# Where in a body's order the maxima, an output cast, a first tap and the weight casts stand, in a fused attention and expert layer

### What is the reference?

```python
# cut to what matters; x and ctx are [16, 256, 256], 16 heads of 16, 4 key/value heads, 8 experts
def layer(x, ctx, query_mask, kv_mask, ...):
    n = layernorm(x)
    Q, K = rope(heads(n @ w_q)), rope(heads(ctx @ w_k))       # K, V repeated for 4 heads each
    V = heads(ctx @ w_v)
    scores = Q @ K.T / sqrt(16)
    scores = where(kv_mask & query_mask, scores, finfo.min)
    x = x + softmax(scores) @ V @ w_out
    n = layernorm(x)
    xc = silu(causal_depthwise_conv3(n) @ pw_w.T + pw_b)
    x1 = n + xc
    logits = x1 @ router_w.T + router_b
    rw = softmax over the top 2 of the 8 logits, 0 elsewhere
    ye = silu(x1 @ expert_w[e].T + expert_b[e])               # all 8 experts
    moe = (sum_e rw[e] * ye[e]) @ out_w.T + out_b
    h = rmsnorm(x1 + moe) * norm_w
    ff = gelu(h @ down_w.T + down_b) @ up_w.T + up_b
    return x + h + ff
```

### What was edited?

TensorE does scores 1 ahead of expert chunk 1, and scores 4 ahead of expert chunk 4. VectorE takes maximum 1 ahead of `onT_lo`. ScalarE copies z and does the first tap ahead of the activation of expert chunk 5. In body -1 ScalarE casts block 1's transposes (`first_hi`) ahead of the weights, and VectorE computes the remainders of all late weights in the middle of body 0, not at the ends of bodies -1 and 0. The layer-norm statistics of block 0 come ahead of the mask steps, some of which come later, and three constants of GpSimd are set after the first reciprocal deviation.

```diff
@@ -398,12 +398,14 @@
             const(g.memset(up_late[HID:P], 0.0), 4)
             const(g.memset(v_aug, 0.0), 5)
             const(g.memset(mx_t, 0.0), 6)
-            const(g.memset(k_stack[MASK_ROW:ST_ROWS], 1.0), 7)
-            const(g.memset(ones_b, 1.0), 8)
-            const(g.memset(bias_rows, 0.0), 9)
-            const(g.memset(z, 0.0), 10)
-            const(g.memset(v_aug[:, :, :, :, DH:DH + 1], 1.0), 11)
+            const(g.memset(ones_b, 1.0), 7)
+            const(g.memset(v_aug[:, :, :, :, DH:DH + 1], 1.0), 8)
             pool.wait_ge(S["id_ready"], 3)
+
+            def later_consts():
+                const(g.memset(k_stack[MASK_ROW:ST_ROWS], 1.0), 9)
+                const(g.memset(bias_rows, 0.0), 10)
+                const(g.memset(z, 0.0), 11)
 
             def ln1_scale(n):
 
@@ -425,6 +427,8 @@
                 m1, m2, n = b - 1, b - 2, b + 1
                 if isinstance(b, int) and b == -1:
                     ln1_scale(0)
+                    pool.wait_ge(S["ln1_rstd"], 1)
+                    later_consts()
                 if Fr:
 
                     wait(pool, "rope_k_step", 3 * n + 3)
@@ -597,7 +601,7 @@
                         s.activation(xn2[:, q], x1[:, o, q], ACT.Identity, bias=shift2[:, q:q + 1],
                                      scale=rstd2[:, q:q + 1]).then_inc(S["xn2_ready"], 1)
                 if M2:
-                    for e in range(3, 6):
+                    for e in range(3, 5):
                         ys_chunk(b, e)
                 if M1:
                     wait(act, "x2T_mm", m1 + 1)
@@ -615,6 +619,7 @@
                         s.activation(cv[:, k], g_bank[0][:, k * T:(k + 1) * T], ACT.Identity, scale=conv_w[:, k, 2:3],
                                      bias=conv_b[:, k:k + 1]).then_inc(S["tap_ready"], 1)
                 if M2:
+                    ys_chunk(b, 5)
                     ys_chunk(b, 6)
                 if M1:
                     wait(act, "conv_step", 4 * m1 + 4)
@@ -646,41 +651,41 @@
                     wait(act, "dn_mm", m2)
                     wait(act, "hT_lo_ready", m2)
                     copy(flat(cT_hi), e_bank[1], "cT_hi_ready")
+                if M1:
+                    wait(act, "u_ready", m1 + 1)
+                    wait(act, "ow_mm", m1 - 1)
+                    copy(flat(u_hi[:, o]), flat(u), "u_hi_ready")
...
+                if live(b + 2):
+                    first_hi(b + 2)
                 if isinstance(b, int) and b == -1:
 
                     act.wait_ge(S["w_in"], 16 * (len(W_SIZES) - 2))
                     copy(w_hi[:, EARLY:MIDDLE], w_late[:, 0:MIDDLE - EARLY], "w_hi_ready")
                     act.wait_ge(S["wx_in"], 16)
                     copy(w_hi[:, MIDDLE:], w_late[:, MIDDLE - EARLY:], "wx_hi_ready")
-                if M1:
-                    wait(act, "u_ready", m1 + 1)
-                    wait(act, "ow_mm", m1 - 1)
-                    copy(flat(u_hi[:, o]), flat(u), "u_hi_ready")
...
-                if live(b + 2):
-                    first_hi(b + 2)
                 if A:
                     wait(act, "pv_mm", 4 * b + 4)
                     wait(act, "oT_mm", 2 * b)
@@ -711,17 +716,6 @@
                 ins.then_inc(S[name], 1)
                 dve.wait_ge(S[name], value)
 
-
-            dve.wait_ge(S["mask_in"], 48)
-            v.tensor_copy(key_m, key_m8).then_inc(S["mask_step"], 1)
-            v.tensor_copy(qry_m, qry_m8).then_inc(S["mask_step"], 1)
-            link(v.tensor_copy(tok_m.rearrange("p b q -> p (b q)"), tok_m8), "mask_step", 3)
-            link(v.tensor_reduce(any_key, key_m, axis=AX.X, op=ALU.max), "mask_step", 4)
-            link(v.tensor_scalar(key_pen, key_m, -1.0, -MASKED, ALU.add, ALU.mult), "mask_step", 5)
-            v.tensor_scalar(key_row, key_pen, any_key, None, ALU.mult).then_inc(S["mask_ready"], 1)
-            v.tensor_scalar(alive_row, qry_m, any_key, None, ALU.mult).then_inc(S["mask_ready"], 1)
-            dve.wait_ge(S["id_ready"], 1)
-            link(v.tensor_scalar(any_diag, ident[0:B, 0:B], any_key, None, ALU.mult), "mask_step", 6)
 
             def alive():
                 dve.wait_ge(S["any_mm"], 1)
@@ -789,6 +783,20 @@
                 for q in range(NT):
                     v.tensor_scalar(xn[:, q], xin[:, h, q], mv1[:, q, 0:1], rstd1[:, q:q + 1], ALU.subtract,
                                     ALU.mult).then_inc(S["xn_ready"], 1)
+
+            ln1_stats(0, 0)
+            dve.wait_ge(S["mask_in"], 48)
+            link(v.tensor_copy(key_m, key_m8), "mask_step", 1)
+            link(v.tensor_reduce(any_key, key_m, axis=AX.X, op=ALU.max), "mask_step", 2)
+            dve.wait_ge(S["id_ready"], 1)
+            link(v.tensor_scalar(any_diag, ident[0:B, 0:B], any_key, None, ALU.mult), "mask_step", 3)
+            link(v.tensor_copy(tok_m.rearrange("p b q -> p (b q)"), tok_m8), "mask_step", 4)
+
+            def mask_rows():
+                v.tensor_copy(qry_m, qry_m8).then_inc(S["mask_step"], 1)
+                link(v.tensor_scalar(key_pen, key_m, -1.0, -MASKED, ALU.add, ALU.mult), "mask_step", 6)
+                v.tensor_scalar(key_row, key_pen, any_key, None, ALU.mult).then_inc(S["mask_ready"], 1)
+                v.tensor_scalar(alive_row, qry_m, any_key, None, ALU.mult).then_inc(S["mask_ready"], 1)
 
             def rope_k_part(n, o):
                 if isinstance(n, int) and n == 0:
@@ -818,8 +826,8 @@
                 M1, M2, M3 = live(b - 1), live(b - 2), live(b - 3)
                 m1, m2, m3, n = b - 1, b - 2, b - 3, b + 1
                 if isinstance(b, int) and b == -1:
-                    ln1_stats(0, 0)
                     alive()
+                    mask_rows()
                     ln1_apply(0, 0)
                     lo_part(xT_lo, g_bank[0], xT_hi, "xT_hi_ready", 0, "xT_lo_ready")
                 if Fr:
@@ -848,11 +856,10 @@
                     v.tensor_tensor(flat(y), e_bank[1], flat(hx), ALU.add).then_inc(S["y_ready"], 1)
                 if A:
                     maxima(b, 0)
+                    maxima(b, 1)
                 if M1:
                     wait(dve, "att_mm", m1)
                     lo_part(onT_lo, g_bank[0], onT_hi, "onT_hi_ready", m1, "onT_lo_ready")
-                if A:
-                    maxima(b, 1)
                 if M1:
 
                     wait(dve, "att_mm", m1 + 1)
@@ -914,6 +921,13 @@
                     lo_part(u_lo[:, o], flat(u), u_hi[:, o], "u_hi_ready", m1, "u_lo_ready")
                 if L1:
                     ln1_stats(b + 2, p)
+                if isinstance(b, int) and b == 0:
+                    dve.wait_ge(S["w_hi_ready"], 1)
+                    v.tensor_tensor(w_lo[:, EARLY:MIDDLE], w_late[:, 0:MIDDLE - EARLY],
+                                    w_hi[:, EARLY:MIDDLE].bitcast(F32), ALU.subtract).then_inc(S["w_lo_ready"], 1)
+                    dve.wait_ge(S["wx_hi_ready"], 1)
+                    v.tensor_tensor(w_lo[:, MIDDLE:], w_late[:, MIDDLE - EARLY:],
+                                    w_hi[:, MIDDLE:].bitcast(F32), ALU.subtract).then_inc(S["wx_lo_ready"], 1)
                 if M2:
                     wait(dve, "rstd3_ready", m2 + 1)
                     wait(dve, "hT_mm", m2)
@@ -944,14 +958,6 @@
                 if L1:
                     wait(dve, "q_mm", b + 2)
                     lo_part(xT_lo, g_bank[0], xT_hi, "xT_hi_ready", b + 2, "xT_lo_ready")
-                if isinstance(b, int) and b == -1:
-                    dve.wait_ge(S["w_hi_ready"], 1)
-                    v.tensor_tensor(w_lo[:, EARLY:MIDDLE], w_late[:, 0:MIDDLE - EARLY],
-                                    w_hi[:, EARLY:MIDDLE].bitcast(F32), ALU.subtract).then_inc(S["w_lo_ready"], 1)
-                if isinstance(b, int) and b == 0:
-                    dve.wait_ge(S["wx_hi_ready"], 1)
-                    v.tensor_tensor(w_lo[:, MIDDLE:], w_late[:, MIDDLE - EARLY:],
-                                    w_hi[:, MIDDLE:].bitcast(F32), ALU.subtract).then_inc(S["wx_lo_ready"], 1)
 
             pipeline(dve, body)
 
@@ -960,7 +966,7 @@
         def _(pe):
             t = nc.tensor
 
-            pe.wait_ge(S["mask_step"], 6)
+            pe.wait_ge(S["mask_step"], 3)
             pe.wait_ge(S["const_ready"], 4)
             t.matmul(e_bank[0][:, 0:B], ones_f[0:B, :], any_diag, start=True, stop=True).then_inc(S["any_mm"], 1)
             pe.wait_ge(S["ident_cast"], 2)
@@ -1125,10 +1131,10 @@
                     if Fr:
                         wait(pe, "xT_lo_ready", n + 1)
                     transposes(g_bank[0], on, "onT_mm")
+                if A:
+                    scores(b, p, 1)
                 if M2:
                     experts(b, p, 1)
-                if A:
-                    scores(b, p, 1)
                 if M1:
                     if isinstance(b, int) and b == 1:
                         pe.wait_ge(S["w_lo_ready"], 1)
@@ -1147,10 +1153,9 @@
                     experts(b, p, 3)
                 if A:
                     scores(b, p, 3)
```

(8 more changed lines are left out.)

### What did one profiled run look like?

The page is one execution under the profiler, slowest core; times in us unless marked ns, Lnnn a source line. Parts: engine busy times, 40 slices in busy tenths (PEclk is TensorE's granted clock), DMA queues, the critical chain, the costliest instruction groups (busy, mean ns, idle before and its releaser), DMA issues.

```text
span 820.1 us, 13783 instructions
## 1 busy us (share of the span) xinstructions
PE 684.5 (83%) x4226; PEld 473.2 (58%) x4226; DVE 501.2 (61%) x1060; ACT 456.7 (56%) x727; POOL 260.1 (32%) x435
## 2 busy tenths in 40 slices
PE   2466689999989898989899898989898998978684
PEld 2323446565747575766666575657666664746453
DVE  6356548475766667585757575775857574653431
ACT  1333365756566665657575656556575756565432
POOL 4221142424234252424242432524242424122301
PEclk9558599999999999999999999999999999999885
DMA  5650313131221202131313122121313030000000
GB/s 177 131 99 15 55 35 54 36 66 36 49 54 38 64 26 44 45 54 34 66 34 63 38 42 59 29 43 42 54 34 66 9 65 11 27 2 14 0 14 13
DMA packets 48802, 37.63 MB, mean 46 GB/s; under 512 B 7840, under 2 KB 39744, under 8 KB 48640
## 3 DMA queue, kind: packets, MB, share of 16 engines
q1 hardware_dynamic: 47408, 36.56, 20.9%
q10 hardware_dynamic: 1360, 0.66, 0.5%
HBM read 16.98 MB, written 4.21 MB: 26 GB/s over the span
## 4 chain that ended last, share of the span: by engine, by line
PE 46%; issue 16%; DVE 13%; POOL 11%; ACT 10%; SPq 1%; ACTq 1%; DMA 1%; POOLq 1%; DVEq 0%
PE e L972 8%; PE e L974 7%; PE e L973 7%; DVE mx L753 5%; PE sc L1007 4%; PE e L977 4%; PE g L1039 3%; ACT work L533 3%; DVE work L894 2%; POOL work L504 2%; PE g L972 2%; POOL hot L495 2%; PE sc L1024 2%; PE g L974 2%; PE g L973 2%
## 5 line engine op out<-in xcount | busy, mean ns | idle before, releaser
L753 DVE TENSOR_REDUCE mx<-sc 128x4 f32<-128x1024 f32 x128 | 153.1, 1219 | 19.8 <-PE sc L1007 19.6
L526 ACT ACTIVATE work<-e 128x512 f32<-128x512 f32 x128 | 74.5, 594 | 106.7 <-PE e L977 106.7
L533 ACT ACTIVATE work<-sc 128x1024 f32<-128x1024 f32 x128 | 124.3, 1028 | 7.4 <-PE sc L1024 6.9
L972 PE MATMUL e<-w_hi,u_hi 128*128 128x512 f32 x256 | 112.6, 440 | 0.0
L1007 PE MATMUL sc<-k_stack,q_stack 97*128 97x256 bf16 x512 | 79.6, 286 | 35.9 <-DVE mx L753 35.7
L974 PE MATMUL e<-w_hi,u_lo 128*128 128x512 f32 x256 | 103.1, 403 | 0.0
L973 PE MATMUL e<-w_lo,u_hi 128*128 128x512 f32 x256 | 102.0, 398 | 0.0
L769 DVE SCALAR_TENSOR_TENSOR work<-work,rw 128x256 f32<-128x256 f32 x224 | 93.9, 483 | 12.7 <-ACT work L526 7.1
L1024 PE MATMUL sc<-q_stack,k_stack 99*128 99x512 bf16 x256 | 72.5, 397 | 23.5 <-ACT work L533 13.6
L1007 PEld LDWEIGHTS sc<-k_stack,q_stack 97*128 97x128 bf16 x512 | 49.8, 102 | 57.1 <-DVE mx L753 43.3
L1039 PE MATMUL g<-work,v_aug 128*32 128x512 f32 x512 | 70.3, 621 | 2.9 <-ACT work L533 2.8
(11 more groups left out here) (178 smaller groups left out, 1581.6 us busy)
## 6 DMA issues: line engine op xcount, KB each, us to landing
q_stack<-qk_t SPq DMA_DIRECT2D x186, 64.0 KB
xin<-in_x_tok SPq DMA_DIRECT2D x16, 256.0 KB, 3.0
ctxin<-in_ctx_T SPq DMA_DIRECT2D x16, 256.0 KB, 3.2
xres<-in_x_tok SPq DMA_DIRECT2D x16, 256.0 KB, 3.9
out_y<-work SPq DMA_DIRECT2D x16, 256.0 KB, 2.0
k_stack<-qk_t SPq DMA_DIRECT2D x96, 32.0 KB
work<-in_w_experts SPq DMA_DIRECT2D x1, 2048.0 KB, 9.4
rope_q<-in_rope_q SPq DMA_DIRECT2D x1, 512.0 KB, 3.5
```

Of the source, the lines that this page charges most:

```text
L526: s.activation(ys[:, e % 4].rearrange("p a d -> p (a d)"), e_bank[e % 2], ACT.Silu).then_inc(S["ys_ready"], 1)
L533: s.activation(probs[:, r % 2, 2 * (c % 2):2 * (c % 2) + 2].rearrange("p g n -> p (g n)"), sc[c % 2], ACT.Exp).then_inc(S["exp_ready"], 1)
L753: v.tensor_reduce(mx[:, q, R * g:R * g + R], sc[(c + 1) % 2].rearrange("p (r n) -> p r n", r=R), axis=AX.X, op=ALU.max).then_inc(S["max_re ...
L972: t.matmul(dst, l_hi, r_hi, start=start, stop=False)
```

### How fast was the old version?

| | before |
|---|---|
| time, median of 3 runs | 825.7 us (820.98 to 827.12) |
| the profiled execution, time / span | 821.88 us / 820.1 us |
| mean granted TensorE clock | 0.937 |
| busy: TensorE, VectorE, ScalarE, GpSimd | 83%, 61%, 56%, 32% of the span |
| chain that ended last | PE 46%, issue 16%, DVE 13%, POOL 11%, ACT 10% |
| a body in the middle | 431.0 to 475.6 us: PE busy 40.33, DVE 30.07, ACT 27.80, POOL 15.78 us |

### Did it help?

Faster: a run takes 3.3% less time than it did.

| | before | after |
|---|---|---|
| median | 825.59 us (4 runs, 820.98 to 827.12) | 797.64 us (4 runs, 796.43 to 798.62) |
| profiled execution, time / span | 821.88 / 820.1 us | 796.43 / 794.6 us |
| mean granted clock | 0.937 | 0.941 |
| TensorE busy | 83% | 86% |

The ratio is 0.9667, 95% interval 0.964 to 0.9694: 28 us off, where 20 were forecast. The medians differ by 28 us and the two profiled executions by 25.5: the profiled execution of the kernel before was 3.7 us faster than its median.

What follows compares the result with a forecast made beforehand. The prediction took VectorE's and ScalarE's chain, not TensorE's work, to bound the loop body. It summed 11 + 4.5 + 4 + 1 to about 20 us off and predicted 807 us, range 800 to 818.

Steps and rivals of the forecast that it cites:

- four terms: Savings summed over the kernel: 11 us in the loop, 4.5 and 4 at the start, 1 from earlier layer-norm statistics.
- Which engines bound a body: Loop body: VectorE's and ScalarE's chain of z, tap, convolution, maxima and maximum transposes; TensorE waits 2.03 us before scores 7.
- The net of 0.8 us a body, 11 us over 14 bodies: Loop bodies with experts and scores: the reordering saves 0.8 us each, 11 us over 14.
- The price of maximum 1: Loop body: `onT_lo` behind maximum 1 comes 0.8 us later, holding the projection up 0.5 us, absorbed by TensorE's 2.03 us.
- the way to the other side that the forecast named: `onT_lo`'s delay passes undiminished to the convolution, and moved remainders collide with first-body queries; slower by over 1% had chance 0.03.
- the 835 us: Whole kernel's time on the other side: 0.5 us a body lost eats the early gain, about 835 us.
- 4.5 us for the casts: Start: moving ScalarE's 5.43 us of weight casts from ahead of block 1's cast gives about 4.5 us.
- 4 us for the remainders: Start: moving 4.42 us of expert-weight remainders from ahead of body 1 into VectorE's 11.94 us idle stretch gives some 4 us.
- 1 us for the statistics: Start: earlier layer-norm statistics may give 1 us more, since later steps there wait for DMA.

### Why the direction was right and the size wrong

The measured time fell by 28 us, from 825.6 to 797.6; the forecast was 20, in a range that ended at 800 (its four terms add up to 20.5, and the 807 us it ended in is 18.7 below 825.7). **The main cause is one step in ScalarE's list:** the copy of z and the first tap of the convolution came ahead of the activation of expert chunk 5. With that alone the kernel took 804.8 us for 826.1, ratio 0.9739. The new start alone took 820.8, ratio 0.9927. The product of the two is 0.9668, the whole change's is 0.9667. The other order edits (scores 1 and 4, maximum 1) took 1.4 us off the tap's median, which is within the intervals.

- *Which engines bound a body.* Forecast: not TensorE's work but the chain of tap, convolution, maxima 5 to 7, because TensorE stood still for 2.03 us ahead of scores 7. Right: with the tap alone ahead, VectorE's 0.83 us of idle before the convolution was gone and a body in the middle fell from about 44.6 to 43.7 us.
- *The net of 0.8 us a body, 11 us over 14 bodies.* This is the step that failed: the loop's edits alone gave 22.7 us. It was too small in two ways. First, the bodies fell by 1.2 us (44.5 to 44.8 became 43.3 to 43.6), 17 us over 14; the tap alone gave 0.95 of that, and the other 0.2 came with the rest, in which VectorE's idle time of 0.80 us ahead of maximum 4 was gone. Second, the sum had no term for the clock. In the trace before, three of the 14 full bodies had a mean granted clock of 0.96, the two in the middle taking 45.5 and 45.9 us for 44.6; after, none had. That is about 3 us between these two traces. Of the 22.7 us in the medians some 6 are more than the bodies' own 17, and the low clock is the likeliest holder of that rest: in 14 of 16 executions of the kernel before on one chip the time went with the mean granted clock, from 821.6 us at 0.939 to 827.3 us at 0.923 (the other two took 826.7 and 827.7 us at 0.937 and 0.950; on another chip the two went together less closely). With seven matmuls in TensorE's wait and no other change the kernel before was 3.0 us faster (ratio 0.9947, 0.9924 to 0.9969), and in its trace one body of 14 was at 0.96 for three, so filling the wait is by itself worth time. The split of the 6 us is not shown, as only one execution of each kernel has a trace.
- *The price of maximum 1.* Forecast: VectorE works in its 1.34 us of idle, `onT_lo` comes 0.8 us later and holds the projection up by 0.5 us, and TensorE's wait absorbs that. Measured: 0.9 and 0.37 us. But VectorE's early idle time was moved, not filled (2.4 us in three waits became 3.1 in two), and TensorE's wait is not what absorbs the delay. The whole change but for the tap took 829.5 us, ratio 1.0035, with 45.2 to 45.4 us a body; TensorE still waited 2.03 us ahead of scores 7, and the convolution's wait for the tap went from 0.85 to 1.72 us. What absorbs it is the time by which the tap comes earlier. So the way to the other side that the forecast named, `onT_lo`'s delay passing through to the convolution, was real, and one edit kept it away; the 835 us put on it is 2 us more than its own terms give (0.5 us in 14 bodies on 825.7, the early gain lost).
- *The start: 4.5 us for the casts, 4 us for the remainders, 1 us for the statistics.* Forecast 9.5, measured 5.3 with the start alone. By the traces the remainders gave what they were given: at block 0's first maximum the changed kernel was 1.4 us ahead (40.83 for 42.23), at body 1 5.6, so 4.2 came between. With the statistics ahead, block 0's tokens were normalised 0.8 us earlier (11.86 for 12.65 us). The casts' term was read rightly, as block 1's cast stood behind them for 4.8 us, but the sum had nothing for a transfer that comes later: block 1's tokens landed 4.3 us later, and the cast began 0.5 us earlier. The queue of weights and tokens waits for VectorE's mask rows. These now came behind other steps and beside GpSimd's memsets, where two of them took 1.96 and 2.29 us for 0.28 and 0.34 (in the kernel before the memsets had met two casts, which took 1.51 and 2.31 us for 0.25 and 0.18), and the first transfer of the queue left at 11.96 us for 9.38. With GpSimd held until the rows were written, the kernel took 792.3 us, 5.3 less. I had read the order of VectorE's list there, and not what ran beside it.

### What carries over to other kernels?

Where a multi-engine body is paced by a chain through several engines, look for the instruction that is ready and stands behind one that is not, as the tap stood behind an activation whose matmuls came later; one such swap was worth 21 us here, all the other edits together some 7 (5 of them at the start). An edit that only fills an engine's idle time with work from later in its list can delay what others wait for, and here that cost time until another edit had shortened the same chain; TensorE's wait at the end of that chain absorbed none of it. Count a TensorE wait for more than its length where the granted clock falls behind it, and before moving constants look at what the other engine does in that stretch and which transfers hang on it.

### What did the runs show of the hardware?

- Some VectorE steps beside a GpSimd memset took as long as the memset: 16x256 elements took 1.96 and 2.29 us beside memsets of 1.83 and 2.27 us, 0.27 and 0.34 us without; a cast of 128x32 elements took 2.31 us beside one of 2.29 us and 0.18 us without; the two layer-norm steps took 2.43 us beside one and 0.71 us without. Others did not: a reduction took 0.41 us beside a memset of 0.53 us and 0.41 us without, and a subtraction of two tiles 0.69 us both ways. The Trainium skill, "SBUF — State Buffer", section "SBUF: two separate sides", says that a VectorE operation in a two-port mode and a GpSimd operation take a shared pair of ports as an exclusive lock, so that whichever starts first keeps it and the other blocks; the trace agrees, as the two steps that began 0.01 and 0.12 us behind a memset both ended 0.14 us behind it, but which mode a step ran in no trace here shows.
- With a wait of 2.03 us in each body and TensorE otherwise busy, the granted clock fell for some 3 us in three to six bodies of 14 (the kernel before, the new start alone, all but the tap), 13 falls in all, each beginning at most 1.6 us after the end of that wait; the other 29 bodies had the wait and no fall. Where the wait was 1.05 us (the tap alone) or filled to 0.52 us (the seven matmuls), and with all the order edits and the old start, one body's clock fell, near the end, and in the 5 us ahead of it the longest wait was another, of 1.3 us for a transfer; with 0.16 us in the whole change none fell.
- The clock of body 1, which has no expert work, was anywhere between 0.59 and 0.76 in the traces, and the body took 42.1 to 47.1 us; a single trace's start says little of an edit there.
